# A hybrid convolution, attention and expert network: new order of steps in the token block, f16 projections, expert weights waited for one by one

## The diff under test

Projections: weights and normalised input are split into two f16 parts (the weights scaled by 64 once, before the first chunk), and each product becomes three f16 matmuls. ScalarE makes the high part of the next chunk and, for each global q and k, a float32 copy (`wide`) beside the f16 high part; VectorE makes the low parts. TensorE does the variance of the next chunk after four groups instead of six.

Token block: TensorE does the logits of chunk s-3 and the second variance of chunk s-2 behind the first fusion product of step s, where before both stood at the end of step s-1. The square root of that variance leads ScalarE's list of the next step. VectorE does the probabilities ahead of the first half of the fusion's low part, the token centring between the two halves, and waits for its own last result in fewer places. GpSimd scatters the rows of chunk s-3 instead of s-4. Several waits name a single piece of a stage instead of all of it.

Experts: tile n (n < 8) waits for the weights of the first n + 1 experts only, and ScalarE and VectorE split the weights of expert n + 1 at the head of tile n; every expert is given one tile at least. The bias is split on 128 partitions of 16 values and put in place through a buffer in DRAM.

```diff
# projections
-                            wt = wg if kind == "g" else wl
+                            src = 0 if kind == "g" else 1
                             for k in range(CT):
-                                last = nc.tensor.matmul(bank[:, 0:CHUNK], wt[:, k, w * C + m * P:w * C + (m + 1) * P], xl[:, half, k, :],
-                                                        start=k == 0, stop=k == CT - 1)
+                                for n, (p, q) in enumerate(SPLITS):
+                                    last = nc.tensor.matmul(bank[:, 0:CHUNK], w16[:, src, p, k, w * C + m * P:w * C + (m + 1) * P], x16[:, half, q, k, :],
+                                                            start=k == 0 and n == 0, stop=k == CT - 1 and n == 2)
...
-        half_g = 6
+        half_g = 4
...
+                def high(c, half):
+                    ge(a, (normed, c + 1))
+                    ge(a, (grp, (c - 1) * NG if not isinstance(c, int) or c >= 1 else 0))
+                    nc.scalar.copy(x16[:, half, 0, :, :], xl[:, half, :, :]).then_inc(x_hi, 1)
...
+                            wait_low(c, j)
+                            nc.scalar.activation(wide[:, j % 2, :], src, ACT.Identity, bias=bg[:, 2 * w + m:2 * w + m + 1], scale=1.0 / WSCALE)
...
+                def low(c, half):
+                    ge(v, (x_hi, c + 1))
+                    nc.vector.tensor_tensor(x16[:, half, 1, :, :], xl[:, half, :, :], x16[:, half, 0, :, :], ALU.subtract).then_inc(x_lo, 1)
# token block, the orders of one step (chunk lags: a 0, b 1, c 2, d 3)
-            for order, stages in ((PE, (("fus1", a, FT), ("mean3", c, 1), ("turn", d, 1), ("ffn1", b, FT), ("var3", c, 1), ("place", d, 1), ("fus2", a, CT), ("turnb", d, 1),
-                                        ("ffn2a", b, 1), ("var1", a, 1), ("ffn2b", b, 1), ("logits", c, 1), ("var2", b, 1))),
-                                  (ACTS, (("exp", d, 1), ("silu1", a, FT), ("sq3", c, 1), ("copy", d, 1), ("silu2", b, FT), ("sqrt3", c, 1), ("copyb", d, 1), ("sq1", a, 1), ("sqrt1", a, 1),
-                                          ("xshi", c, 1), ("ysq2a", b, 1), ("zhi", a, CT), ("ysq2b", b, 1), ("sqrt2", b, 1))),
-                                  (DVE, (("recip2", c, 1), ("scale2", c, 1), ("res2", c, CT), ("lo1", a, 2), ("prob", d, 1), ("centre3", c, 1), ("rank", d, 1),
-                                         ("lo2", b, 2), ("pick", d, 1), ("res1", a, CT), ("recip3", c, 1), ("xn", c, 1), ("recip1", a, 1), ("xslo", c, 1), ("scale1", a, 1),
-                                         ("z", a, CT), ("zlo", a, 1), ("logit", c, 1))),
+            "pe": (("fus1", 0, 0), ("logits", 3, 0), ("var2", 2, 0), ("fus1", 0, 1), ("fus1", 0, 2), ("fus1", 0, 3), ("mean3", 2, 0), ("turn", 3, 0),
+                   ("ffn1", 1, 0), ("ffn1", 1, 1), ("ffn1", 1, 2), ("ffn1", 1, 3), ("var3", 2, 0), ("place", 3, 0), ("fus2", 0, 0), ("fus2", 0, 1),
+                   ("turnb", 3, 0), ("ffn2", 1, 0), ("var1", 0, 0), ("ffn2", 1, 1)),
+            "act": (("sqrt2", 2, 0), ("exp", 3, 0), ("silu1", 0, 0), ("silu1", 0, 1), ("silu1", 0, 2), ("silu1", 0, 3), ("sq3", 2, 0), ("copy", 3, 0),
+                    ("silu2", 1, 0), ("silu2", 1, 1), ("silu2", 1, 2), ("silu2", 1, 3), ("sqrt3", 2, 0), ("copyb", 3, 0), ("sq1", 0, 0), ("sqrt1", 0, 0),
+                    ("xshi", 2, 0), ("ysq2", 1, 0), ("zhi", 0, 0), ("zhi", 0, 1), ("ysq2", 1, 1)),
+            "dve": (("logit", 3, 0), ("recip2", 2, 0), ("scale2", 2, 0), ("res2", 2, 0), ("res2", 2, 1), ("prob", 3, 0), ("lo1", 0, 0), ("centre3", 2, 0),
+                    ("lo1", 0, 1), ("rank", 3, 0), ("lo2", 1, 0), ("lo2", 1, 1), ("pick", 3, 0), ("res1", 0, 0), ("res1", 0, 1), ("recip3", 2, 0),
+                    ("xn", 2, 0), ("recip1", 0, 0), ("xslo", 2, 0), ("scale1", 0, 0), ("z", 0, 0), ("z", 0, 1), ("zlo", 0, 0)),
# experts: TensorE
                 def up_project(n, e):
                     t.wait_ge(x_out, n + 1)
+                    if n < EXPERTS:
+                        t.wait_ge(w_lo, 2 * (n + 1))
...
                 def down_project(n, e):
+                    if n == 0:
+                        t.wait_ge(b_moved, 16 * 2)
...
-                t.wait_ge(b_moved, 16 * 3)
-                t.wait_ge(w_lo, 2 * EXPERTS)
# experts: ScalarE (VectorE alike, with low_weights)
-                for e in range(EXPERTS):
+                def high_weights(e):
                     a.wait_ge(ld_w[e % 2], 32 * (e // 2 + 1))
...
                 for n in range(NST):
+                    if n + 1 < EXPERTS:
+                        high_weights(n + 1)
# experts: bias
-                first = b2s[0:1, :]
-                nc.vector.tensor_scalar(first, first, WSCALE, None, ALU.mult).then_inc(b_step, 1)
+                nc.vector.tensor_scalar(b2s[:, :], b2s[:, :], WSCALE, None, ALU.mult).then_inc(b_step, 1)
...
+                    sp.dma_start(bias_rows.rearrange("j (p n) -> p j n", p=P), b2t[:, :, :]).then_inc(b_moved, 16)
...
+                sp.dma_start(b2r[0:3, :, :].rearrange("p e n -> p (e n)"), bias_rows).then_inc(b_moved, 16)
```

More of the change, by code:

```diff
@@ L726, in token_projections @@
         grp = sem("i_grp")
-        hi_done = sem("i_hi_done")
+        hi_done, w_hi, w_lo, x_hi, x_lo = (sem("i_" + n) for n in ("hi_done", "w_hi", "w_lo", "x_hi", "x_lo"))
         ev_a, ev_d = sem("i_ev_act"), sem("i_ev_dve")
@@ L889, in body @@
                             root(c + 1)
-                        evacuate(c, half, range(half_g, NG))
+                        evacuate(c, half, range(half_g, 7))
+                        if more:
+                            high(c + 1, 1 - half)
+                        evacuate(c, half, range(7, NG))
                 peeled(a, NI, body)
@@ L934, in _ @@
                 ge(v, (ld_w, 16 * 6))
+                for src, wt in enumerate((wg, wl)):
+                    ge(v, (w_hi, src + 1))
+                    nc.vector.scalar_tensor_tensor(w16[:, src, 1, :, :], wt[:, :, :], WSCALE, w16[:, src, 0, :, :], ALU.mult, ALU.subtract).then_inc(w_lo, 1)
+                low(0, 0)
                 def body(i):
@@ L944, in body @@
                             normalise(c + 1, 1 - half, i + half)
+                            low(c + 1, 1 - half)
                         evacuate(c, half, range(half_g, NG))
@@ L1668, in token_block @@
[L1668 to L1673, removed]
-            total = 0
[L1675 to L1678, removed]
+        ORDER = {
[5 rows of a table added]
+                    ("xshi", 2, 0), ("ysq2", 1, 0), ("zhi", 0, 0), ("zhi", 0, 1), ("ysq2", 1, 1)),
[4 rows of a table added]
+        }
@@ new lines, in token_block @@
+        SPAN = {"prob": 9, "rank": 3, "pick": 8, "logit": 3, "silu1": 2, "silu2": 2, "ysq2": 2, "copy": 2, "copyb": 2}
+        DONE = {"pe": pe_done, "act": act_done, "dve": dve_done, "pool": pool_done}
+        COUNT, RUNS = {}, {}
+        live = lambda c: 0 <= c < NCHUNK
+        for engine, stages in ORDER.items():
+            total = 0
+            for s in range(-1, NCHUNK + 3):
+                for stage, lag, m in stages:
+                    if live(s - lag):
+                        total += SPAN.get(stage, 1)
+                        COUNT[stage, s - lag, m] = COUNT[stage, s - lag] = (DONE[engine], total)
+                        RUNS.setdefault(stage, []).append((total, s - lag, m))
@@ L1747, in _ @@
             def _(g):
-                for key in POOL:
-                    stage, c, m = key
-                    x = c % 2
[L1751 to L1761, removed]
-                        half = slice(w * CT, (w + 1) * CT)
[L1763 to L1775, removed]
-                                    nc.gpsimd.indirect_dma_start(xrows[:, :], bass.IndirectOffsetOnAxis(slot[:, d % NR, k, tile:tile + 1], 0),
-                                                                 rows[:, d % NR, k, tile, :], None).then_inc(scattered[d % NR], 16)
@@ new lines, in residual_bias, with residual_shift, attention_rows @@
+                def residual_bias(c, m):
+                    ge(g, (ld_l[c % 2], 16 * (c // 2 + 1)))
+                    nc.gpsimd.tensor_scalar(xl[:, c % 2, m, :], xl[:, c % 2, m, :], b_f2[:, m:m + 1], None, ALU.add).then_inc(pool_done, 1)
+                def residual_shift(c, m):
+                    ge(g, (ld_1[c % 2], 16 * (c // 2 + 1)))
+                    nc.gpsimd.tensor_scalar(x1[:, c % 2, m, :], x1[:, c % 2, m, :], shift[:, 1, m:m + 1], None, ALU.add).then_inc(pool_done, 1)
+                def attention_rows(c):
+                    x = c % 2
+                    ge(g, (ld_a[x], 16 * NATT * (c // 2 + 1)))
+                    nc.gpsimd.tensor_tensor(raw[:, x, 0, :, :], raw[:, x, 0, :, :], rden[:, x, :, :], ALU.mult).then_inc(pool_done, 1)
+                    ge(g, after("mulg", c), after("fus1", c - 2, 3))
+                    for w in range(2):
+                        nc.gpsimd.tensor_copy(att[:, x, 0, w * CT:(w + 1) * CT, :], raw[:, x, w, :, :]).then_inc(pool_done, 1)
+                    for w in range(2):
```

(156 more changed lines are left out.)

267 lines of the change are left out of this document (144 added, 123 removed), and 1 row of the table ORDER.

## The computation

```python
x = x + conv_attention(_gn(x), Wk, Wq, Wv, rel_h, rel_w)      # 7 x 7 windows
t = _to_tokens(x)
def _L1_attn_ref(x, ...):
    x_global = global_mha(x, g_in_w, g_in_b, g_out_w, g_out_b, 8)   # qkv = x @ in_w.T + in_b
    x_local = local_mha(x, t_in_w, t_in_b, t_out_w, t_out_b, 4)     # window of 5
    x_comb = jnp.concatenate([x_global, x_local], axis=-1)
    x_fused = jax.nn.silu(x_comb @ fus_w1.T + fus_b1) @ fus_w2.T + fus_b2
    x = layer_norm(x + x_fused, gn_g, gn_b)
    x_ffn = jax.nn.silu(x @ ffn_w1.T + ffn_b1) @ ffn_w2.T + ffn_b2
    return layer_norm(x + x_ffn, fn_g, fn_b)
t = t + _L1_attn_ref(_ln_t(t), ...)
def _L1_ffn_ref(x, gate_w, gate_b, W1, b1, W2, b2):
    probs = jax.nn.softmax(xf @ gate_w + gate_b, axis=-1)
    top2_vals, top2_idx = jax.lax.top_k(probs, 2)                   # 2 of 8 experts a token
    cw = zeros.at[token, top2_idx].add(top2_vals)
    def step(acc, params):
        w1, bb1, w2, bb2, we = params
        h = jax.nn.gelu(xf @ w1 + bb1, approximate=False)
        y = h @ w2 + bb2
        return (acc + we[:, None] * y, None)
    ...
t = t + _L1_ffn_ref(_ln_t(t), ...)
x = _from_tokens(t, x)
```

## The kernel as it stood

| quantity | value |
|---|---|
| median of 3 runs | 5207.48 us (5202.05 to 5210.22) |
| the profiled execution's own time | 5212.05 us |
| its span in the profile | 5210.4 us, 96578 instructions |
| TensorE matmuls busy | 4343.3 us, 83% |
| TensorE weight loads busy | 2542.1 us, 49% |
| VectorE busy | 3113.3 us, 60% |
| ScalarE busy | 2376.8 us, 46% |
| GpSimd busy | 458.8 us, 9% |
| moved by DMA | 392.92 MB, mean 75 GB/s |

### One profiled run, no edit

The page is one execution under the profiler, slowest core; times in us unless marked ns, Lnnn a source line. Parts: engine busy times, 40 slices in busy tenths (PEclk is TensorE's granted clock), DMA queues, the critical chain, the costliest instruction groups (busy, mean ns, idle before and its releaser), DMA issues. The chain is left out here.

```text
span 5210.4 us, 96578 instructions
## 1 busy us (share of the span) xinstructions
PE 4343.3 (83%) x33952; PEld 2542.1 (49%) x33952; DVE 3113.3 (60%) x5236; ACT 2376.8 (46%) x3652; POOL 458.8 (9%) x396
## 2 busy tenths in 40 slices
PE   6554888989755699999999999999995877772995
PEld 3333666656444344444444444455552434332994
DVE  3212665644365677777777777777772566665333
ACT  1012444432232255555555555555553555553662
POOL 0001000000000000000000000000002344421331
PEclk9787999999877699999999999999997988886997
DMA  2333443435523301111020202020003222213436
GB/s 92 109 80 78 92 91 86 92 109 166 162 81 95 89 29 50 40 37 47 37 54 36 54 29 59 32 55 36 30 28 92 78 64 86 68 37 109 134 91 182
DMA packets 289739, 392.92 MB, mean 75 GB/s; under 512 B 84307, under 2 KB 264335, under 8 KB 280495
## 3 DMA queue, kind: packets, MB, share of 16 engines
q1 hardware_dynamic: 265570, 292.19, 21.5%
q10 hardware_dynamic: 12016, 67.13, 3.1%
q0 software_dynamic: 11776, 28.14, 1.6%
HBM read 193.43 MB, written 193.84 MB: 74 GB/s over the span
## 5 line engine op out<-in xcount | busy, mean ns | idle before, releaser
L1423 DVE TENSOR_REDUCE kpart<-kmps 128x1 f32<-128x448 f32 x2744 | 1580.7, 621 | 253.2 <-PE kmps L1331 246.6
L1393 ACT ACTIVATE kprob<-kscore 128x896 f32<-128x896 f32 x1400 | 1278.2, 917 | 946.8 <-PE kscore L1347 946.8
L1357 PE MATMUL kacc<-kprob,kvs 128*64 128x448 f32 x5600 | 1306.1, 543 | 10.0 <-ACT kprob L1393 10.0
L1331 PE MATMUL kmps<-kks,kqs 96*64 96x448 f16 x5488 | 927.8, 359 | 27.3 <-DMA kvs<-scratch_gv 25.6
L1347 PE MATMUL kscore<-kqs,kks 97*64 97x448 f16 x5600 | 775.7, 354 | 12.4 <-DMA kqs<-kmt 6.6
L1331 PEld LDWEIGHTS kmps<-kks,kqs 96*64 96x64 f16 x5488 | 323.6, 109 | 499.7 <-DVE kpart L1423 207.9
L1347 PEld LDWEIGHTS kscore<-kqs,kks 97*64 97x64 f16 x5600 | 328.9, 110 | 450.1 <-issue 319.6
L1357 PEld LDWEIGHTS kacc<-kprob,kvs 128*64 128x64 f32 x5600 | 385.2, 137 | 236.0 <-ACT kprob L1393 103.3
L561 PE MATMUL hscore<-hnaug,hcaug 128*112 128x280 f32 x896 | 253.5, 427 | 126.9 <-DMA hnaug<-in_onehot_dram 108.3
L494 ACT COPY hprobT<-htps 100x448 f32<-100x448 f32 x224 | 108.7, 535 | 320.9 <-PE htps L576 320.9
L561 PEld LDWEIGHTS hscore<-hnaug,hcaug 128*112 128x112 f32 x896 | 155.5, 184 | 192.7 <-DMA hnaug<-in_onehot_dram 108.5
(11 more groups left out here) (260 smaller groups left out, 5192.5 us busy)
## 6 DMA issues: line engine op xcount, KB each, us to landing
scratch_xrows<-kfill ACTq DMA_DIRECT2D x56, 1040.0 KB, 4.0
ext<-scratch_xrows SPq DMA_DIRECT2D x56, 260.0 KB, 3.1
hcaug<-scratch_caug SPq DMA_DIRECT2D x28, 462.0 KB
cy<-scratch_yrows SPq DMA_DIRECT2D x28, 448.0 KB, 12.9
hnaug<-scratch_nmap SPq DMA_DIRECT2D x28, 434.0 KB
hvwin<-scratch_vmap SPq DMA_DIRECT2D x112, 100.0 KB
kqs<-scratch_gq SPq DMA_DIRECT2D x48, 196.0 KB, 6.0
kks<-scratch_gk SPq DMA_DIRECT2D x24, 392.0 KB, 7.5
```

What stands on the lines that cost most here:

```text
L1331: last = nc.tensor.matmul(mps[h * QT:(h + 1) * QT, m % NMB, 0:CHUNK], qs[target][0:SPLIT, chunk, h, j * QT:(j + 1) * QT], ks[target][0:SPL ...
L1357: ins = nc.tensor.matmul(acc[at:at + 2 * HD, 0:CHUNK], vs[s][:, kt, h, :, :].rearrange("p a d -> p (a d)"), prob[:, kt % NPB, h, :], start ...
L1393: nc.scalar.activation(prob[:, kt % NPB, :, :], score[:, kt % 2, :, 0:CHUNK], ACT.Exp, scale=float(HD) ** -0.5).then_inc(expd, 1)
L1423: nc.vector.tensor_reduce(part[:, j, kc:kc + 1], mps[:, m % NMB, 0:CHUNK], AX.X, ALU.max).then_inc(reduced, 1)
```

## A guess before measuring

TensorE was taken to set the pace of all three stages. From 5207 us, 62 (projections), 53 (token block) and 20 (experts) were subtracted, giving 5072 us, between 5030 and 5120.

## Timing with the edit

The edit saved 3.4% of the run time.

| quantity | before | after |
|---|---|---|
| median | 5208.85 us (5202.05 to 5214.7, 4 runs) | 5032.32 us (5022.13 to 5036.16, 4 runs) |
| span in the profile | 5210.4 us | 5034.4 us |
| TensorE matmuls busy | 4343.3 us, 83% | 4252.3 us, 84% |
| VectorE busy | 3113.3 us, 60% | 3105.9 us, 62% |
| ScalarE busy | 2376.8 us, 46% | 2409.4 us, 48% |

The ratio after to before is 0.9658, with a 95% interval of 0.9639 to 0.9678: 176.5 us less by the medians.

What follows compares the result with a forecast made beforehand.

Steps and rivals of the forecast that it cites:

- Projections: Projection stage: three f16 matmuls replace each float32 product, saving 4.5 us a chunk over 14 chunks, about 62 us.
- Token block: Token block's 13 steps: reordering and moved work give back about 4 us a step, 50 to 55 us.
- Experts: Experts stage: waiting for one expert starts it some 35 us earlier, splits give back about 2 us each; net 20 us.
- the weight split falls beside the load: Projections: the one-off split of the weights was to fall beside the load; no separate time given.
- The wait for the silu outputs: Token block: TensorE's wait of 7.3 us a step; only a third expected back.
- The second variance: Token block: moving it and the logits behind the first fusion product hides its 2.1 us wait and the logits gap.
- The way to end slower: Token block: delayed square root and exponential make TensorE wait 10 us more in each of 14 steps, about 5230 us; slower 0.02.

## Looking back

### Why the prediction was right in direction and short in size

The change made the kernel 176.5 us faster (5208.85 to 5032.32 us, ratio 0.9658, interval 0.9639 to 0.9678), where 135 us were forecast, 5072 us. The measured time lies inside the range given, but only 2 us above its lower bound of 5030 us: the term for the token block was 44 us too small, the other two within 2 us. The main cause of the 176.5 us is the token block, 97 us, and in it VectorE's new order, without which the kernel took 5074.0 us; the f16 projections gave 62 us and the expert weights waited for one by one 18 us.

**Projections: right.** It was said that TensorE alone sets the pace there, that three f16 matmuls take less than one float32 product, 4.5 us a chunk and 62 us in all, and that the new copies fit in idle time. The chunk got 4.6 us shorter (21.9 to 17.3 us), TensorE is still busy all of the steady stretch, and the stage is 62 us shorter (340.0 to 278.3 us). The remark that the weight split falls beside the load was wrong by 3 us: the first projection starts 24.3 us into the stage, not 21.1.

**Token block: the mechanism half right, the size wrong.** About 4 us a step were forecast, 50 to 55 us; the steady step got 8.6 us shorter (48.7 to 40.1), the stage 97 us, and with the old block alone put back the kernel took 5127.8 us, 95.5 us more. This is the main cause of the outcome and of the miss. Four things in that term were off:

- The wait for the silu outputs. A third of 7.3 us was expected back, since "the token centring still follows the probabilities on VectorE". It does, but both moved ahead of the second half of the fusion's low part, which waits for ScalarE's silu outputs. Behind the centring, through ScalarE's square and its next silu outputs, waits TensorE. The centring starts 10.3 us behind the second variance in place of 18.2, and TensorE's wait fell from 7.3 to 2.4 us a step, two thirds. What has to be read is not whom the centring follows but what the first of the pair waited for. With VectorE's order alone put back the wait was 6.2 us and the kernel took 5074.0 us, 41.7 us more. With the logits and the second variance alone put back it took 5046.33 us, 14.0 us more; with both, 5124.25 us, 91.9 us more. So VectorE's order is worth 78 us on its own and TensorE's 50, and together 92. The wait for the silu outputs was 7.4 us with both orders old and 1.2 us with VectorE's alone new; TensorE's new order shortened it by 1.2 us beside VectorE's old order and lengthened it by 1.2 us, to 2.4, beside the new one.
- The clock. The forecast counted idle time only. Behind the wait of 7.92 us six matmuls took 2.42 us at a granted clock of 0.50, behind the one of 2.51 us they take 1.31 us at 1.00; over the steady steps the granted clock rose from 0.85 to 0.96 and TensorE's busy time fell by 2.8 us a step, a third of the gain, with no matmul fewer. The two levels are 1.2 and 2.4 GHz. The Trainium skill, TensorE: Matmul & The Clock Gate, section HAM oscillation — how this bites in real kernels, describes a kernel whose TensorE comes out of each wait for data at the lower clock; the trace agrees for the long waits here, with 0.50 behind the 7.92 us.
- The second variance. Moving it was to hide its wait of 2.1 us; the wait is still 13.9 / 8 = 1.7 us a step, as one fusion product and the logits in front of it end before ScalarE has both squares. Only the gap at the logits, 1.7 us, went away. A new wait for VectorE's residual, 9.9 / 8 = 1.2 us, was not foreseen; with GpSimd's elementwise work cut to 8 of 448 columns it was gone.
- The step itself. 595 / 13 = 45.8 us mixes the shorter first steps with the steady ones of 48.7 us; the 9.8 us of idle time read from it were 11.2.

**Experts: right.** 20 us were forecast, 35 sooner less 2 us for each of seven tiles; the first tile starts 13.5 us into the stage in place of 50.9, 37 us sooner, and 19 us are given back, 18 net. The place where they are given back is in part another one than was said. The waits view from 4603 to 4680 us, and the DMA queue's timeline there:

```profile
...
PE etps L2289 <- DMA ext<-scratch_xrows: 10.5, 3, 3.6
```

```profile
...
4603.77 17.94 SPq L2238 DMA_DIRECT2D estage<-in_moe_W_dram  x8
4622.72 0.38 SPq L2242 DMA_DIRECT2D ext<-scratch_xrows  x1
```

The queue that loads weights and rows issues in one order; the rows of the fifth tile go out at 4622.72 us, behind eight weight loads that wait for their buffers over 17.94 us, and TensorE waits 10.5 us in three places for rows. That this order is the cause was read from the trace, not tried.

**The way to end slower** was that the square root and exponential, behind two more TensorE products, delay the first silu and add 10 us to each of 14 steps. That did not come: the fusion products wait less than 0.1 us a step for their banks (0.6 us in eight steps). The time given for it, about 5230 us, does not follow from the forecast's own numbers: 5072 + 14 x 10 = 5212 us, which lies within the spread of the old time (5202.05 to 5214.7 us) and is not slower.

**Correction to the description of the change.** It says that GpSimd scatters the rows of chunk s-3 instead of s-4. Both kernels scatter those of chunk s-3 in step s: the old code counts from the chunk whose attention rows it has just made, which is s+1. No number of the forecast came from it.

Contention of GpSimd with VectorE looked like a cause, since a routing product took 2.18 us in the old order and 0.43 us in the new. With GpSimd's elementwise work on 8 of 448 columns the step got 1.75 us shorter in the old orders and 1.83 us in the new, so it is not the difference between them. The finer waits show no part beside the old orders: the old block whole took 5127.8 us, the new one with both orders old 5124.25 us, with intervals that overlap. Two things stay open: whether the finer waits carry something under the new orders, and which of VectorE's two moves, the probabilities' or the centring's, carries its gain.

### What to carry to other kernels

In a pipeline where each engine keeps a fixed order, follow the operation that another engine waits for back to the first wait in front of it on its own engine, and move it ahead of that wait. Do not add the gains of two reorderings that act on the same wait. Count the clock beside the idle time: a wait long enough to leave TensorE at its lower level costs its own length and the slow matmuls behind it. Take the price of a step from the steady steps, not from the stage divided by their number.

### What the runs showed of the hardware that was not expected

- VectorE's product of two SBUF tensors of 112x256 took 2.18 us where it started 0.25 us behind a GpSimd operation of 2.16 us, and 0.43 us where none ran. The reduction of the same step (112x256) took 0.42 us both with a GpSimd operation running beside it and without one.
- Six f16 matmuls of 448 columns took 2.42 us behind waits of 5.01, 7.44 and 7.92 us, and 1.31 us behind one of 2.51 us; the granted clock was 0.50 in the slow stretches and 1.00 in the fast one. With both orders old, cutting GpSimd's elementwise work to 8 of 448 columns shortened the wait from 7.4 to 5.1 us and left the matmuls behind it slow: TensorE was busy 305.15 us in eight steps with the longer wait and 310.93 us with the shorter.
